# Transposes and a gather on two 64-row halves of the matmul array instead of on 128-row blocks

### Which function is being tuned?

```python
x = x + gnn(_layernorm(x), adj, Wq, bq, Wk, bk, Wv, bv, beta)
#   scores = q k / sqrt(HD) + beta * adj, masked where adj == 0
#   probs  = softmax(scores);  out = probs @ v            (64 x 64 per graph and head)
...
scores = jax.nn.sigmoid(jnp.einsum('bld,d->bl', normed, Wr) + br)
k = max(1, int(round(ROUTE_FRAC * l)))                    # 10 of 64
_, idx = jax.lax.top_k(-scores, k)
...
w = scores / (jnp.sum(scores, axis=1, keepdims=True) + 1e-06)
pooled = jnp.einsum('bl,bld->bd', w, normed)
mix_out = (normed + scores[..., None] * pooled[:, None, :]) @ Wm + bm
merged = jnp.where(attn_mask[..., None], attn_out, mix_out)
```

### What was edited?

Both stages are turned from 128-row blocks into two blocks of 64 rows, one for each graph of the tile, and the two blocks write two different banks of the accumulator memory. A tile has 12 transposes of 64 x 128 in place of 6 of 128 x 128; the gather has 24 matmuls with 64 rows and 11 columns (10 selected, 1 pooled) in place of 12 with 128 rows and 22 columns. The layout of `Z` and the views that read the results follow, and the wait for the last read of the scores stands ahead of a piece of feed-forward instead of in the second `turn_probs`.

```diff
--- before.py
+++ after.py
@@ -27,7 +27,8 @@
 TOPK = 10
 SELN = GB * TOPK
 SROWS = HEADS * TOPK
-ZT = 2 * TOPK + 2
+ZG = TOPK + 1
+ZT = 2 * ZG
 YS, YM, YW = SELN, SELN + 3 * GB, 112
 EPS = 1e-5
 MASKED = -9.0e15
@@ -227,10 +228,10 @@
                 "p c (b k) -> p c b k", k=HQ * TOPK)[:, :, :, TOPK * i:TOPK * i + TOPK]
 
         def gathered(buf):
-            return buf[:, :, :].rearrange("p c (t k) -> p c t k", k=2 * TOPK)
+            return buf[:, :, :].rearrange("p c k -> p (c k)").rearrange("p (x b k) -> p b x k", b=2, k=TOPK)
 
         def pooled(buf, i):
-            return buf[:, :, YS + GB * i:YS + GB * (i + 1)].rearrange("p c (t k) -> p c t k", k=2)
+            return buf[:, :, YS + GB * i:YS + GB * (i + 1)].rearrange("p c (t b) -> p b c t", b=2)
 
         def ctx_head(buf, i):
             return buf[HD * i:HD * i + HD, :].rearrange("p (c b q) -> p c b q", c=KC, q=TOPK)
@@ -246,8 +247,12 @@
         PT_BANK, PV_BANK, T2_BANK, V2_BANK, K2_BANK = [0, 2, 0, 2], [4, 5, 4, 5], [4, 0, 1, 5], [3, 2, 4, 5], [0, 1, 3]
         BC_BANK, GP_BANK, YT_BANK, Q2_BANK, PW_BANK, S2_BANK = 2, 4, 5, 1, 0, 2
         PT2_BANK, CX_BANK, O_BANK, MIX_BANK, SC_BANK, T3_BANK = 4, 0, 3, [3, 4, 5, 0], [0, 3, 1, 2], [0, 3, 2, 4]
-        gp_all = psum[:, GP_BANK, 0:KC * TILES * ZT].rearrange("p (c t k) -> p c t k", t=TILES, k=ZT)
-        gp_gathered, gp_pooled = gp_all[:, :, :, 0:2 * TOPK], gp_all[:, :, :, 2 * TOPK:ZT]
+        gp_all = psum[:, GP_BANK:GP_BANK + 2, 0:KC * TILES * ZG].rearrange("p b (x k) -> p b x k", k=ZG)
+        gp_gathered = gp_all[:, :, :, 0:TOPK]
+        gp_pooled = gp_all[:, :, :, TOPK].rearrange("p b (c t) -> p b c t", t=TILES)
+        Z_graph = Z[:, :, :].rearrange("p t (b k) -> p t b k", k=ZG)
+        Z_sel, Z_pool = Z_graph[:, :, :, 0:TOPK], Z_graph[:, :, :, TOPK]
+        iota_graph = iota.rearrange("p (b k) -> p b k", k=TOPK)
         PARTS = 6
         PART = HC // PARTS
 
@@ -1086,13 +1091,14 @@
                 steps.settle()
                 steps.done(dve.reciprocal(rsum[:, :], ssum_e[:, :]))
                 steps.done(dve.tensor_scalar(unchosen[:, :], rank[:, :], float(TOPK), None, ALU.is_ge))
-                steps.done(dve.tensor_tensor(Z[:, :, 0:2 * TOPK], iota.unsqueeze(1).to_broadcast([P, TILES, 2 * TOPK]),
-                                             rank[:, :].unsqueeze(2).to_broadcast([P, TILES, 2 * TOPK]), ALU.is_equal))
+                steps.done(dve.tensor_tensor(
+                    Z_sel, iota_graph.unsqueeze(1).to_broadcast([P, TILES, 2, TOPK]),
+                    rank[:, :].unsqueeze(2).unsqueeze(3).to_broadcast([P, TILES, 2, TOPK]), ALU.is_equal))
                 steps.settle()
                 steps.done(dve.tensor_tensor(share[:, :], score[:, :], rsum[:, :], ALU.mult))
                 steps.settle()
                 halves = half.unsqueeze(1).to_broadcast([P, TILES, 2])
-                dve.tensor_tensor(Z[:, :, 2 * TOPK:ZT], halves, share[:, :].unsqueeze(2).to_broadcast([P, TILES, 2]),
+                dve.tensor_tensor(Z_pool, halves, share[:, :].unsqueeze(2).to_broadcast([P, TILES, 2]),
                                   ALU.mult).then_inc(s["z_set"], 1)
                 if first:
                     dve.wait_ge(s["k2_bias_set"], 1)
@@ -1129,7 +1135,7 @@
 
                 steps.done(dve.tensor_tensor(score_m[:, :], score[:, :], unchosen[:, :], ALU.mult))
                 steps.done(dve.tensor_tensor(whole_share[:, :], ssum[:, :], rsum[:, :], ALU.mult))
-                dve.tensor_copy(Y_sel, Z[:, :, 0:2 * TOPK])
+                dve.tensor_copy(Y_sel.rearrange("p t (b k) -> p t b k", k=TOPK), Z_sel)
                 dve.tensor_copy(Y_tiles[:, :, YM:YM + 2], unchosen[:, :].unsqueeze(2).to_broadcast([P, TILES, 2]))
                 steps.settle()
                 steps.done(dve.tensor_tensor(score_g[:, :, :], halves,
@@ -1430,12 +1436,14 @@
                     last.then_inc(s["s_ps"], 1)
 
                 def turn_probs(t):
+                    pe.wait_ge(s["const_in"], 16)
                     pe.wait_ge(s["p_exp"], count(g, TILES, t + 1))
-                    if t == 1:
-                        pe.wait_ge(s["s_read"], count(g, TILES, TILES))
                     for a in range(PAIRS):
-                        o = psum[:, PT_BANK[t] + a // 3, (a % 3) * P:(a % 3) * P + P]
-                        last = pe.transpose(o, space_p[:, (t * PAIRS + a) * P:(t * PAIRS + a + 1) * P], ident)
+                        for b in range(2):
+                            own = slice(b * NODES, (b + 1) * NODES)
+                            o = psum[:, PT_BANK[t] + b, a * NODES:(a + 1) * NODES]
+                            last = pe.transpose(o, space_p[own, (t * PAIRS + a) * P:(t * PAIRS + a + 1) * P],
+                                                ident[own, own])
                     last.then_inc(s["pt_ps"], 1)
 
                 def weigh(t):
@@ -1448,7 +1456,7 @@
                         for n, (i, j) in enumerate(((0, 0), (0, 1), (1, 0))):
                             for b in range(2):
                                 o = psum[b * NODES:(b + 1) * NODES, PV_BANK[t], a * 2 * VW:(a + 1) * 2 * VW]
-                                col = slice(a * P + b * NODES, a * P + (b + 1) * NODES)
+                                col = slice((b * PAIRS + a) * NODES, (b * PAIRS + a + 1) * NODES)
                                 rhs = vB[:, t % 2, j, b, :].rearrange("p (e k) -> p e k", e=2)[:, :, a * VW:(a + 1) * VW]
                                 last = pe.matmul(o, pT[t % 2][i][:, col], rhs, start=(n == 0), stop=(n == 2))
                     last.then_inc(s["pv_ps"], 1)
@@ -1475,6 +1483,7 @@
                     scores(t)
                 also(FFN_O, FFN_K)
                 fill1(FILL1[TILES])
+                pe.wait_ge(s["s_read"], count(g, TILES, TILES))
                 fill(FILL[0])
                 turn_probs(0)
                 turn_probs(1)
@@ -1517,9 +1526,11 @@
                 pe.wait_ge(s["z_set"], count(g, 1, 1))
                 for c in range(KC):
                     for t in range(TILES):
-                        o = (c * TILES + t) * ZT
-                        last = pe.matmul(bank(GP_BANK)[:, o:o + ZT], nh[:, t, c * P:(c + 1) * P], Z[:, t, :],
-                                         start=True, stop=True)
+                        o = (c * TILES + t) * ZG
+                        for b in range(2):
+                            own = slice(b * NODES, (b + 1) * NODES)
+                            last = pe.matmul(bank(GP_BANK + b)[:, o:o + ZG], nh[own, t, c * P:(c + 1) * P],
+                                             Z[own, t, b * ZG:(b + 1) * ZG], start=True, stop=True)
                 last.then_inc(s["gp_ps"], 1)
                 also(FFN_1 + 1)
                 fill(FILL[8])
```

### Where does the old version spend its time?

One profiled execution on the slowest core, in us unless ns is written; L12 is line 12 of the kernel. 1 busy time (PEld: TensorE's weight loads), 2 busy tenths in 40 slices (PEclk: granted clock), 3 DMA queues, 4 the chain that ended last, 5 costly groups with the idle time before them and its releaser, 6 DMA issues.

```text
span 1842.6 us, 46129 instructions
## 1 busy us (share of the span) xinstructions
PE 1785.5 (97%) x18257; PEld 1079.8 (59%) x18257; DVE 1110.0 (60%) x3191; ACT 919.6 (50%) x1665; POOL 727.1 (39%) x991
## 2 busy tenths in 40 slices
PE   6789999999999999999999999999999999999989
PEld 3565655656566565655656565565655656565554
DVE  6765664747656574765747556574765747466450
ACT  4546455454554546355454555545455454545533
POOL 2234344434343433443444433443444344434422
PEclk9779999999999999999999999999999999999999
DMA  5210101001010100101001010100101001010000
GB/s 177 69 39 11 39 20 35 20 14 34 16 39 20 34 10 16 39 20 34 24 11 34 16 39 20 34 15 13 36 20 36 23 11 34 16 39 19 15 14 18
DMA packets 70796, 54.03 MB, mean 29 GB/s; under 512 B 47418, under 2 KB 70548, under 8 KB 70548
## 3 DMA queue, kind: packets, MB, share of 16 engines
q1 hardware_dynamic: 70548, 50.60, 9.7%
HBM read 25.01 MB, written 12.58 MB: 20 GB/s over the span
## 4 chain that ended last, share of the span: by engine, by line
PE 86%; DVE 9%; POOL 2%; issue 2%; ACT 0%; DMA 0%; DVEq 0%; POOLq 0%; SPq 0%; ACTq 0%
PE psum L1263 47%; PE psum L1329 16%; PE psum L1555 5%; PE psum L1521 3%; PE psum L1271 2%; PE psum L1428 2%; PE psum L1453 2%; PE psum L1438 2%; PE psum L1544 2%; POOL x L562 2%; PE psum L1597 1%; DVE x L1005 1%; DVE space_u L994 1%; PE psum L1300 1%; DVE scratch L1080 1%
## 5 line engine op out<-in xcount | busy, mean ns | idle before, releaser
L508 POOL TENSOR_TENSOR hT_lo<-space_g,hT_hi 128x512 f16<-128x512 f32 x192 | 222.2, 1157 | 361.1 <-ACT hT_hi L643 361.1
L1263 PE MATMUL psum<-space_n,w_hi 128*128 128x512 f16 x1152 | 344.6, 381 | 1.6 <-DVE space_n L921 1.6
L500 POOL TENSOR_TENSOR rstd<-ve,minus_half 128x1 f32<-128x1 f32 (+1 forms) x192 | 116.8, 608 | 382.4 <-DVE neg_mean L909 380.5
L1329 PE MATMUL psum<-w_hi,hT_lo 128*128 128x384 f16 x768 | 250.8, 327 | 0.0
L1329 PE MATMUL psum<-w_hi,hT_hi 128*128 128x384 f16 x768 | 250.6, 326 | 0.0
L1329 PE MATMUL psum<-w_lo,hT_hi 128*128 128x384 f16 x768 | 250.5, 326 | 0.0
L1263 PE MATMUL psum<-space_n,w_lo 128*128 128x512 f16 x576 | 218.8, 380 | 0.0
L642 ACT ACTIVATE space_g<-psum,vecs 128x512 f32<-128x512 f32 x192 | 132.1, 688 | 170.6 <-PE psum L1263 170.2
L1263 PEld LDWEIGHTS psum<-space_n,w_hi 128*128 128x128 f16 x1152 | 107.4, 98 | 127.8 <-issue 3.7
L994 DVE TENSOR_TENSOR space_u<-psum,space_u 128x768 f16<-128x768 f32 x64 | 60.8, 951 | 157.9 <-ACT space_u L703 157.9
L985 DVE TENSOR_TENSOR space_p<-psum,mask 128x768 f32<-128x768 f32 x64 | 61.3, 958 | 126.0 <-PE psum L1428 126.0
(11 more groups left out here) (247 smaller groups left out, 4094.1 us busy)
## 6 DMA issues: line engine op xcount, KB each, us to landing
vB<-space_v SPq DMA_DIRECT2D x256, 49.5 KB, 2.0
xin<-x_dram SPq DMA_DIRECT2D x16, 768.0 KB, 4.8
out_dram<-resid SPq DMA_DIRECT2D x64, 192.0 KB, 1.9
hT_hi<-L_ffn_W_dram SPq DMA_DIRECT2D x4, 576.0 KB, 4.0
adj_in<-adj_dram SPq DMA_DIRECT2D x16, 128.0 KB, 4.6
hT_lo<-L_ffn_W_dram SPq DMA_DIRECT2D x3, 576.0 KB, 3.9
hT_hi<-L_gnn_Wv_dram SPq DMA_DIRECT2D x1, 576.0 KB, 5.9
hT_hi<-L_gnn_Wk_dram SPq DMA_DIRECT2D x1, 576.0 KB, 7.0
```

Of the source, the lines that this page charges most:

```text
L500: steps.done(pl.tensor_tensor(rstd[:, t, :], ve[:, t, :], minus_half[:, 0:n], ALU.pow))
L508: pl.tensor_tensor(hT[1][:, m, :], gel[m % 2][:, :], hT[0][:, m, :], ALU.subtract)\
L1263: last = pe.matmul(o, lhs(k, a), rhs(k, b), start=(n == 0), stop=(n == total_ - 1))
L1329: last = pe.matmul(bank(6 + t % 2, width=D), hT[a][:, m, t * P:(t + 1) * P], w_2[b][:, m, :], start=(n == 0), stop=(n == 3 * HC - 1))
```

### How long did it take before?

| | before |
|---|---|
| time, median of three | 1847.3 us |
| profiled execution: its own time, its span | 1844.54 us, 1842.6 us |
| busy: TensorE matmul, weight load | 97%, 59% |
| busy: VectorE, ScalarE, GpSimd | 60%, 50%, 39% |
| chain that ended last: TensorE, VectorE, GpSimd | 86%, 9%, 2% |
| granted TensorE clock, mean | 0.983 of full speed |
| transposes of the probabilities (L1438), 384 records | 51.6 us busy, 277 ns each |
| gather and pooling (L1521), 384 records of 12 x 16 matmuls | 47.7 us busy, 274 ns each |

### What happened to the run time?

The edit hardly moved the run time (+0.49%).

The changed kernel took 1858.1 us, the median of 9 executions (1840.21 to 1864.09), beside 1847.83 us for the kernel before (9 executions, 1844.82 to 1852.33). The ratio is 1.0049 with a 95% interval of 1.0028 to 1.0070: slower by half a per cent. The kernel before keeps within 7.5 us, the changed one is spread over 24 us. The execution that left the trace is the fastest of the nine, 1840.21 us with a span of 1838.2 us; its mean granted clock is 0.980 of full speed, that of the other eight 0.967 to 0.973. So the trace shows the work, and the times of the other eight have to be explained by something that it shows little of.

A forecast was written before the change was run, and what follows sets the result against it. It took TensorE, busy 97% of the span, as the bound: 0.78 us of transpose savings minus 0.4 for shape changes, gather about nothing, put at about 0.45 us a group, 7 us in all, gave 1840 us, range 1828 to 1856.

The forecast's parts named there:

- The transposes overlap, minus 0.26 us a tile, one tile's share lost: Probability transposes: half pairs at 60 to 70 ns, not 109, save 1.04 us a group; one tile waits for VectorE, leaving 0.78.
- Each change of array shape costs 0.1 us, four new ones a group, 0.4 in all: TensorE's path: switching between wide and part-array matmuls costs about 0.1 us; some four new switches take back 0.4 us a group.
- Net minus 0.45 us a group: Whole group of tokens: transpose savings less shape changes, gather about nothing, leave about 0.45 us a group, 7 us in all.
- The gather is paid by its loads and gains about nothing: Gather: 119 ns a record goes to loading a 128-column stationary block, so halving its 22 columns brings nothing by itself.
- The feared way to the other side: Gather and transposes: 64-row loads don't overlap, gather 5.1 to 5.7 us a group, about 1885 us; slower by over 0.2%: 0.23.
- the sum itself: Whole kernel: transposes' 0.78 us minus 0.4 for shape changes, gather about nothing, net about 0.45 us a group, 1840 us.

### Why was the prediction wrong?

It forecast 1840 us and faster; the kernel became slower, 1858.1 us against 1847.8. The traced work did what was forecast, and the sum lacked the term that decided.

- *The transposes overlap, minus 0.26 us a tile, one tile's share lost.* Right in kind, off in size: a pair of half transposes took 86 ns, not 60 to 70, so the first two tiles went from 1.31 us to 1.03, 0.28 less and not 0.52; the last tile went from 0.81 to 0.52. The tile in front of the second weighing gained nothing, as forecast, because VectorE's 0.88 us ends that wait.
- *Each change of array shape costs 0.1 us, four new ones a group, 0.4 in all.* Right in size, too many in number. The first transpose follows the wide matmul in 0.26 us against 0.16; the 2.06 us against 1.95 of the piece behind is the same loss seen in the chain, for transposes and piece together went from 3.26 us to 3.09. The last tile's stretch lost another 0.1 us (3.03 against 2.92 behind it): some 0.2 us a group. The Trainium skill, "TensorEngine Tiling (Array Packing)", Key Properties, says that changing the tiling mode drains the engine; the trace fits that, at 0.1 us for a stretch.
- *Net minus 0.45 us a group.* The terms themselves give 0.78 - 0.4 = 0.38 us. At full clock it was 109.61 - 109.27 = 0.34 us, 5 us in 15 groups: 0.17 us on the first two tiles (3.26 to 3.09) and 0.18 on the last (3.73 to 3.55). That it came so near is partly luck, since the gain and the price of the shape changes were both put too high. With the transposes changed alone the kernel took 1841.1 us against 1845.3, at the edge of the noise (ratio 0.9967 to 1.0000).
- *The gather is paid by its loads and gains about nothing; if loads didn't overlap, 1885 us.* Right in time: 2.85 us for 48 half records, 2.86 for 24 whole ones, with loads of 188 ns against 192. The feared way to the other side didn't happen. The Trainium skill, "TensorEngine Tiling (Array Packing)", Key Properties, says that tiles can load weights and multiply in parallel; the trace agrees, with 48 loads of 188 ns inside 2.85 us. The Trainium skill, "TensorE: Matmul & The Clock Gate", LDWEIGHTS, says that a load's time goes by columns and not rows; the trace agrees, with 188 ns for 64 rows and 192 for 128.
- *The step that failed is the sum itself: a gather of equal length was taken to cost nothing, because the clock was taken as given.* With the gather halved alone, the transposes as before and the group at full clock unchanged (109.63 us against 109.61), the kernel took 1854.6 us against 1845.3, and its clock was 0.976 to 0.978 against 0.981 to 0.984. Its trace shows where: behind six gathers of 15 the clock fell to half, for 3.4 or 6.8 us, at about 1.6 and 3.15 us each, 12.7 us in all. In the kernel before there were three of 15, all of 3.4 us, 4.6 us in all: that is 8 of the 10 us between the two traced executions. The falls of the kernel before could have been read beforehand, since its clock by stretch shows 0.50 at 217.4 us right behind a gather.

So the main cause of the slower time is the granted clock of TensorE, which falls to 1.2 GHz behind the gather on two half arrays more often and for longer than behind the gather on the whole array: putting the halved gather into the kernel that has only the halved transposes moves it from 1841.1 to 1858.0 us, at the same 109.25 to 109.27 us a group at full clock. The Trainium skill, "TensorE: Matmul & The Clock Gate", What's actually happening, says that a low clock is the default and that activity releases it. The traces fit that in so far as the falls in mid-run stand behind one stage alone, but the busy share of the profile doesn't tell it: with the gather halved alone TensorE counted as busy in 1.90 of 1.90 us before the fall at 327.5 us. What it is about the halved gather that lowers the clock stays open: rows, columns, the number of matmuls and the banks changed together.

Two more things stay open. The halved gather costs 9 us by itself and 17 us on top of the halved transposes. The length of a group may have a part in that: with two matmuls more per group (109.70 us) the changed kernel took 1856.7 us, no more than without them, and with one more (109.48 us) 1863.6, four executions each. Where a gather lies in time may decide: the three falls of the kernel before begin 549.5 us apart, and three with the gather halved alone 440.3 us apart. No rule was found; one that expected 1848 us with two matmuls more and at least 1875 with one failed.

And of the changed kernel only its two shortest executions left a trace. In the traces of all the kernels run, 26 falls begin between 200 and 1770 us, every one 1.9 to 4.1 us after the first matmul of a gather and none behind the transposes. That the falls of the changed kernel's long executions stand there too is argued from this and from their clock (0.966 to 0.975), and not seen. The start-up differs as well, by 5 us among the traces (the second gather starts at 213.4 to 218.7 us), too little for a spread of 24 us.

### What carries over to other kernels?

Before a stage is made "free" by halving its blocks, look at the granted clock in the few us behind it: a stage behind which the clock already falls now and then can fall more often when it is cut up at equal length, and that can cost more than the change saves elsewhere. When two parts of a change are independent, as here, time them apart: the transposes alone took 1841.1 us against 1845.3, and the loss would have been seen to lie in the gather (1854.6 us alone). And when a change widens the spread of the times, compare the mean clock of the executions before looking for a slower instruction; one trace, here the shortest execution, can show a faster kernel than the median is.

### What did the runs show of the hardware?

- A fall of the clock behind a whole-array gather began 3.3 to 3.6 us after its first matmul (four cases in mid-run, two kernels) and lasted 3.4 us. Behind a halved gather of the same length falls began 1.9 to 4.1 us after it, and some lasted 6.8 us.
- Two float32 weight loads of 64 rows side by side take the time of one of 128 rows: 48 records in 2.85 us, 59 ns each, though each load is 188 ns long in the trace.
- Half the columns on half the rows isn't half the time for these float32 transposes: 86 ns for a pair of 64-column transposes, 109 ns for one of 128 columns.
- Matmuls of 0.43 us added to every group of 109 us, 6.5 us in all, did not show in the time (1856.7 us with them, four executions, 1858.0 without): with a clock that falls now and then, the time isn't the sum of the work.
